# Windowed attention on eight cores: 64-row by 32-column matmul tiles for single heads, two shared PSUM banks, one copy of the turned keys

### What does this kernel compute?

```python
# HEADS = 16, DIM_HEAD = 64, WINDOW = 32, DIM = 128, DEPTH = 6, 256 tokens for each core
def local_attention(q, k, v):
    bq = q.reshape(b, h, nw, w, d)                      # nw = 8 windows of w = 32 tokens
    bk2, bv2 = look(k), look(v)                         # each window beside the window before it
    sim = einsum('bhwie,bhwje->bhwij', bq, bk2) * 8.0   # 32 x 64 scores for each head and window
    sim = where(mask, -max, sim)
    return einsum('bhwij,bhwje->bhwie', softmax(sim), bv2)

x = _layernorm(x0)
y = ffn stack of x:
for i in range(DEPTH):
    x = attn_layer(shift_tokens(x), Wqkv[i], q_scale[i], k_scale[i], Wo[i]) + x
    x = ffn_layer(shift_tokens(x), ln_g[i], ln_b[i], W1[i], b1[i], W2[i], b2[i]) + x
return x0 + block_attention(layernorm(x0)) + x
```

### What does the change do?

- A score matmul now handles one head and one window: 64 rows by 32 columns of weights, 64 moving columns. There are twice as many. Even heads (rows 0 to 63) go to one PSUM bank and odd heads (rows 64 to 127) to the other. The mixes are done in the same way.
- Scores (columns 0 to 255) and mixes (columns 256 to 511) share these two banks. So the matmuls wait for the last VectorE reader of both kinds: the mask and scores of half 1 are followed by the mixes of half 0, which now wait until the scores of half 1 have been read (`shifted`).
- The mask is two bf16 matmuls of 256 columns in place of one of 512. For half 1 it stands directly ahead of the scores, one stage later in the program.
- `kT` holds the turned keys once: one 128x512 copy in place of two 64x512.
- No zero blocks: the memsets of `k2`, seven of the eight slots of `v2`, and ScalarE's zeroing copies (two at the start, three in stage 1) go.

```diff
-        k2 = sb("k2", [P, 2, 2, 2, TILES * PAIRS * 2, WINDOW])
+        kT = sb("kT", [P, 2, 2, TILES * PAIRS * 2, WINDOW])
-        v2 = sb("v2", [P, WINDOWS, 2, 2, HALF // 2])
+        v2 = sb("v2", [P, WINDOWS, 2, HALF // 2])
-        score_bank, mix_bank, ffn_bank, stat_bank = (bank(n) for n in ("score", "mix", "ffn", "stats"))
+        attn_banks = ctx.enter_context(nc.psum_tensor("attn", [P, 2, 512], F32))
+        ffn_bank, stat_bank = bank("ffn"), bank("stats")
+        SCORES, MIXES = slice(0, HALF // 2), slice(HALF // 2, HALF)
...
-                    to = par * 2 * WINDOW + w % 2 * WINDOW
+                    to = par * DIM_HEAD + w % 2 * WINDOW
...
-            nc.gpsimd.memset(v2[:, 0:V2_POOL], 0.0).then_inc(v2_zeroed, 1)
-            nc.gpsimd.memset(k2[:, 1], 0.0).then_inc(k2_zeroed[1], 1)
+            nc.gpsimd.memset(v2[:, 0], 0.0).then_inc(v2_zeroed, 1)
...
-                    for par in range(2):
-                        rows = slice(par * DIM_HEAD, (par + 1) * DIM_HEAD)
-                        nc.scalar.activation(
-                            by_window(k2[rows, h, par])[:, t * 2 * PAIRS:(t + 1) * 2 * PAIRS],
-                            turn_bank[0][rows, :].rearrange("p (n o k) -> p n o k", o=2, k=WINDOW),
-                            COPY).then_inc(k2_ready[h], 1)
+                    nc.scalar.activation(by_window(kT[:, h])[:, t * 2 * PAIRS:(t + 1) * 2 * PAIRS],
+                                         turn_bank[0][:, :].rearrange("p (n o k) -> p n o k", o=2, k=WINDOW),
+                                         COPY).then_inc(kT_ready[h], 1)
...
-                if s == 1:
-                    first_zeros()
...
-                    nc.vector.tensor_reduce(peak[:, h], heads(score_bank[:, :]), AX.X, ALU.max).then_inc(peak_done[h], 1)
+                    nc.vector.tensor_reduce(peak[:, h].rearrange("q (e p) -> q e p", e=2), of_bank(attn_banks[:, :, SCORES]),
+                                            AX.X, ALU.max).then_inc(peak_done[h], 1)
...
-            nc.vector.memset(k2[:, 0], 0.0).then_inc(k2_zeroed[0], 1)
...
-            def mask(u, h):
+            def attended(u, h, i):
+
+                if live(u):
+                    pe.wait_ge((shifted, normed)[i - PROBS][h], u + 1)
+
+            def mask(u, h, after):
 
                 if live(u):
-
-                    wait_chunk_before(pe, shifted, u, h)
+                    attended(*after)
...
-                    nc.tensor.matmul(score_bank[:, :], ident16[:, :], windows16[:, u % TILES].rearrange("p h j -> p (h j)"),
-                                     start=True, stop=False, skip_group_check=True)
+                    for e in range(2):
+                        nc.tensor.matmul(attn_banks[:, e, SCORES], ident16[:, :],
+                                         windows16[:, u % TILES].rearrange("p h j -> p (h j)"),
+                                         start=True, stop=False, skip_group_check=True)
...
                 for p in range(PAIRS):
-                    for w in range(TWIN):
-                        rows = slice(w * WINDOW, (w + 1) * WINDOW)
-                        last = nc.tensor.matmul(score_bank[rows, p * P:(p + 1) * P], qT[:, h, p, rows],
-                                                window_keys(t, w, h, p),
-                                                start=False, stop=True, skip_group_check=True)
+                    for e in range(2):
+                        for w in range(TWIN):
+                            rows = slice(w * WINDOW, (w + 1) * WINDOW)
+                            last = nc.tensor.matmul(attn_banks[rows, e, p * DIM_HEAD:(p + 1) * DIM_HEAD],
+                                                    qT[head_rows(e), h, p, rows], window_keys(t, w, h, p)[head_rows(e)],
+                                                    start=False, stop=True, skip_group_check=True)
                 last.then_inc(scored[h], 1)
...
-                wait_chunk_before(pe, normed, u, h)
-                if u == 0:
-                    pe.wait_ge(pT0_ready, 1)
+                attended(*after)
                 for p in range(PAIRS):
-                    for w in range(TWIN):
-                        rows = slice(w * WINDOW, (w + 1) * WINDOW)
-                        last = nc.tensor.matmul(mix_bank[rows, p * P:(p + 1) * P], pT[:, h, p, rows],
-                                                v2[:, t * TWIN + w, :, h, p * DIM_HEAD:(p + 1) * DIM_HEAD],
-                                                start=True, stop=True, skip_group_check=True)
+                    at = HALF // 2 + p * DIM_HEAD
+                    for e in range(2):
+                        for w in range(TWIN):
+                            rows = slice(w * WINDOW, (w + 1) * WINDOW)
+                            last = nc.tensor.matmul(attn_banks[rows, e, at:at + DIM_HEAD], pT[head_rows(e), h, p, rows],
+                                                    v2[head_rows(e), t * TWIN + w, h, p * DIM_HEAD:(p + 1) * DIM_HEAD],
+                                                    start=True, stop=True, skip_group_check=True)
                 last.then_inc(mixed[h], 1)
...
             for s in range(UNITS + 2):
+                mask(s - 2, 1, (s - 2, 0, PROBS))
                 score(s - 2, 1)
                 project(s - 1, 0, Q, (s - 2, 1, V))
                 if s == 2:
                     first_mix()
-                mix(s - 2, 0)
-                if s > 1:
-                    mask(s - 1, 0)
+                mix(s - 2, 0, (s - 2, 1, PROBS))
                 turn_probs(s - 2, 1, (s - 2, 0, PROBS))
                 project(s - 1, 1, K, (s - 1, 0, K))
-                mix(s - 2, 1)
+                mix(s - 2, 1, (s - 2, 0, MIXED))
...
                 widen_values(s - 2)
+                mask(s - 1, 0, (s - 2, 1, MIXED))
...
-                mask(s - 1, 1)
                 turn_keys(s - 1, 1, (s - 1, 1, Q))
```

More of the change, by code:

```diff
@@ L39 @@
 CROSSES = 2
-V2_POOL, V2_ACT = 3, 2
 GUESS = float(0x5F3759DF)
@@ L120, in layers_kernel @@
         windows = sb("windows", [P, TILES, 2 * WINDOW])
-        windows16 = sb("windows16", [P, TILES, CHEADS, 2 * WINDOW], BF16)
+        windows16 = sb("windows16", [P, TILES, PAIRS, 2 * WINDOW], BF16)
         blocks = sb("blocks", [P, P])
@@ L183, in layers_kernel @@
         turn_bank = [bank("turn0"), bank("turn1")]
-        score_bank, mix_bank, ffn_bank, stat_bank = (bank(n) for n in ("score", "mix", "ffn", "stats"))
+        attn_banks = ctx.enter_context(nc.psum_tensor("attn", [P, 2, 512], F32))
+        ffn_bank, stat_bank = bank("ffn"), bank("stats")
+        SCORES, MIXES = slice(0, HALF // 2), slice(HALF // 2, HALF)
         STAT = slice(NF * P, (NF + 1) * P)
-        first_bank, first_var = (stat_bank, mix_bank), (ffn_bank, score_bank)
+        first_bank, first_var = (stat_bank, attn_banks[:, 0]), (ffn_bank, attn_banks[:, 1])
         def sems(names):
@@ L196, in layers_kernel @@
             "loaded_x loaded_centring loaded_ident loaded_windows loaded_vectors loaded_rotary loaded_scales loaded_first")
-        mean_set, zeroed, v2_zeroed, v2_rest_zeroed, copied16 = sems(
-            "mean_set zeroed v2_zeroed v2_rest_zeroed copied16")
-        k2_zeroed, = pairs("k2_zeroed")
+        mean_set, zeroed, v2_zeroed, copied16 = sems("mean_set zeroed v2_zeroed copied16")
         loaded_wqkv0 = sems("loaded_wk0 loaded_wq0 loaded_wv0")
@@ L221, in layers_kernel @@
         v_crossed, = sems("v_crossed")
-        k_turned, q_turned, k2_ready, qT_ready = pairs("k_turned q_turned k2_ready qT_ready")
+        k_turned, q_turned, kT_ready, qT_ready = pairs("k_turned q_turned kT_ready qT_ready")
         scored, peak_done, shifted, probs_ready = pairs("scored peak_done shifted probs_ready")
@@ L263, in window_keys, with head_rows, of_bank, bank_order @@
             even, odd = sorted((at(own), at(other)))
-            return k2[:, h].rearrange("p e o n k -> p e (o n) k")[:, :, even:odd + 1:odd - even]
+            return kT[:, h].rearrange("p o n k -> p (o n) k")[:, even:odd + 1:odd - even]
+        def head_rows(e):
+            return slice(e * DIM_HEAD, (e + 1) * DIM_HEAD)
+        def of_bank(ap):
+            return ap.rearrange("q e (p d) -> q e p d", d=DIM_HEAD)
+        def bank_order(ap):
+            return ap.rearrange("q (p e d) -> q e p d", e=2, d=DIM_HEAD)
         def by_tile(ap):
@@ L328, in move @@
                 for par in range(2):
-                    to = par * 2 * WINDOW + w % 2 * WINDOW
+                    to = par * DIM_HEAD + w % 2 * WINDOW
                     values = vn[w * WINDOW:(w + 1) * WINDOW, t, par:par + 1].rearrange("k o h c -> k o (h c)")
-                    sp.dma_start(v2[to:to + WINDOW, first:first + n, par].rearrange("k s h c -> k s (h c)"),
+                    sp.dma_start(v2[to:to + WINDOW, first:first + n].rearrange("k s h c -> k s (h c)"),
                                  values.broadcast_to([WINDOW, n, HALF])).then_inc(done, 16)
@@ L350, in _ @@
                     at_least(sp, mixed[h], u - TILES + 1)
```

(47 more changed lines are left out.)

### Where does the old version spend its time?

How to read it: one execution, slowest core, us unless ns; L and a number is a source line. 1 busy time by engine, 2 the same in 40 slices (tenths; PEclk the granted TensorE clock), 3 DMA queues, 4 the chain that set the end, 5 groups by cost and what they waited for, 6 DMA issues and landing times. The chain is left out here.

```text
span 290.1 us, 7631 instructions; the slowest of 8 cores (284.1 to 290.1 us)
## 1 busy us (share of the span) xinstructions
PE 253.6 (87%) x2647; PEld 180.5 (62%) x2670; DVE 216.4 (75%) x562; ACT 195.9 (68%) x354; POOL 164.0 (57%) x182
## 2 busy tenths in 40 slices
PE   3676997999899899899899999998998998997664
PEld 3234666667667667567577576667577576676453
DVE  3488892797896897896897887887977987976312
ACT  4047767868768769768768678588588588577223
POOL 8367463558556558466467467575665665464000
PEclk9999997999999999999999999999999999999777
DMA  5962460791501792302785105745005406006000
GB/s 116 232 201 62 104 204 1 151 298 63 130 0 22 180 284 67 92 2 56 161 274 116 39 2 116 189 189 129 21 0 129 151 0 145 4 1 139 3 0 9
DMA packets 14294, 29.63 MB, mean 102 GB/s; under 512 B 2864, under 2 KB 5040, under 8 KB 14256
## 3 DMA queue, kind: packets, MB, share of 16 engines
q1 hardware_dynamic: 13392, 28.65, 37.9%
q10 hardware_dynamic: 864, 0.49, 0.8%
HBM read 17.20 MB, written 0.13 MB: 60 GB/s over the span
## 5 line engine op out<-in xcount | busy, mean ns | idle before, releaser
L931 PE MATMUL proj<-wqkv,x_attn 128*128 128x512 f32 x144 | 81.5, 649 | 7.6 <-ACT sq L484 4.2
L408 POOL TENSOR_TENSOR rcos<-rcos,rsin 128x512 f32<-128x512 f32 x24 | 30.4, 1269 | 33.6 <-DVE rcos L687 33.6
L484 ACT ACTIVATE sq<-proj 128x512 f32<-128x512 f32 x48 | 28.6, 597 | 28.4 <-PE proj L931 13.6
L914 PE MATMUL turn<-ident,qkr 128*128 128x128 f32 x192 | 30.4, 282 | 9.7 <-POOL qkr L415 8.1
L431 POOL TENSOR_TENSOR rcos<-rcos,rsin 128x512 f32<-128x512 f32 x24 | 30.5, 1271 | 10.9 <-DVE rcos L687 10.9
L424 POOL TENSOR_TENSOR rsin<-q_raw,tables 128x512 f32<-128x512 f32 x24 | 30.5, 1271 | 9.4 <-ACT q_raw L491 9.4
L514 ACT ACTIVATE k<-turn 64x512 f32<-64x512 f32 x48 | 28.4, 591 | 10.2 <-PE turn L914 9.6
L415 POOL TENSOR_TENSOR qkr<-rcos,rnorm 128x512 f32<-128x512 f32 x24 | 25.1, 1044 | 17.6 <-issue 15.4
L931 PEld LDWEIGHTS proj<-wqkv,x_attn 128*128 128x128 f32 x144 | 22.8, 199 | 16.7 <-issue 16.1
L673 DVE TENSOR_REDUCE ssum<-sq 128x16 f32<-128x1024 f32 x24 | 29.3, 1220 | 4.9 <-ACT sq L484 4.6
L687 DVE TENSOR_TENSOR rcos<-proj,tables 128x512 f32<-128x512 f32 x48 | 32.7, 682 | 0.2 <-ACT q_raw L491 0.2
(11 more groups left out here) (111 smaller groups left out, 456.1 us busy)
## 6 DMA issues: line engine op xcount, KB each, us to landing
v<-vn SPq DMA_DIRECT2D x72, 128.0 KB, 2.4
wqkv<-in_Wqkv_dram SPq DMA_DIRECT2D x11, 768.0 KB, 10.3
wo<-in_Wo_dram SPq DMA_DIRECT2D x6, 512.0 KB, 6.8
v<-vn SPq DMA_DIRECT2D x36, 64.0 KB, 2.0
w<-in_W_dram SPq DMA_DIRECT2D x6, 341.0 KB, 6.8
w<-in_W_dram SPq DMA_DIRECT2D x6, 192.0 KB, 7.9
wqkv<-in_Wqkv_dram SPq DMA_DIRECT2D x3, 256.0 KB, 9.0
rotary<-in_rotary_dram ACTq DMA_DIRECT2D x1, 256.0 KB, 4.3
```

What stands on the lines that cost most here:

```text
L408: nc.gpsimd.tensor_tensor(rcos[:, h, K], rcos[:, h, K], rsin[:, h, K], ALU.add).then_inc(k_added[h], 1)
L484: nc.scalar.activation(sq[:, h, i], proj_bank[i][:, :], ACT.Square).then_inc(squared[i][h], 1)
L914: return nc.tensor.transpose(out, in_, ident[:, :])
L931: nc.tensor.matmul(proj_bank[h if i == V else i][:, :], x_attn[:, tokens(u)], wqkv[:, layer(u) % 2, h, i], start=True, stop=True).then_inc ...
```

### How fast was the old version?

| what | before |
|---|---|
| median of 3 runs | 293.44 us (293.24 to 293.44) |
| profiled execution | 292.24 us, span of its slowest core 290.1 us |
| TensorE matmuls busy | 253.6 us, 87% of the span |
| VectorE busy | 216.4 us, 75% |
| ScalarE busy | 195.9 us, 68% |
| GpSimd busy | 164.0 us, 57% |
| score matmuls (128x32 weights, 128 columns) | 768 records, 25.9 us busy |
| mix matmuls (128x32 weights, 128 columns) | 768 records, 26.2 us busy |
| ScalarE copies of the turned keys (64x512) | 48, 28.4 us busy, mean 591 ns |

### What did the forecast say?

TensorE, its matmuls busy 87% of the span, was taken to bound the kernel where the change acts. 12 x (0.8 + 0.1 - 0.55) = 4.2, plus 2, is about 6 us saved: 287.5 us, range 279 to 298.

### Did it help?

Slower: a run takes 3.4% more time than it did.

The changed kernel takes 302.68 us (median of 4 executions, 301.61 to 308.08) against 293.34 us before (median of 4, 291.88 to 293.44). The ratio is 1.034, 95% interval 1.030 to 1.038: 3.4% slower, where 287.5 us was forecast and the range ended at 298. The profiled execution of the changed kernel is the longest of its four.

What follows compares the result with a forecast made beforehand.

Steps and rivals of the forecast that it cites:

- Shorter score and mix matmuls: TensorE's score and mix stages: 64 records' starts span 0.65 us for 0.85; 0.2 us off, four times a unit, 0.8 us.
- The masks: TensorE's masks, split into two matmuls: 0.05 us added a unit.
- The new wait: Mixes of half 0 wait for the subtraction, ending at 163.45 us; they began at 162.96 us: 0.5 us added a unit.
- The zeroing copies: ScalarE's three zeroing copies, 2.93 us, delay the variance TensorE waits for: 2 us saved once, with the start.
- ScalarE's saved key copy: ScalarE is freed of one 0.59 us key copy in each half, mostly slack: 0.1 us saved a unit.
- strongest other way: Row halves take turns or issue costs more: no matmul saving, shared banks add 0.55 us a unit; 299 us; slower 0.23.

### Why was the prediction wrong?

The forecast was 287.5 us, about 6 us less than before. The kernel took 302.68 us, 9.3 us more.

**What was left out made the loss: how TensorE's instructions arrive.** The prediction priced the doubled score and mix instructions only by the time to issue them and put the supply of instructions at nothing. The change doubles them, so TensorE needs 34 blocks of instructions in place of 22. When a block is due while weights fill the DMA engines (78% busy and more in the 3 us ahead of 33 of the 34 stops of 0.9 us or more on the eight cores), it comes late, and TensorE stops for up to 4 us in the middle of a group, with a cause that no semaphore names. Each of these 34 stops ends 1.3 to 1.6 us behind a packet of the instruction queue, and the places where they stand lie multiples of 256 instructions apart. Unnamed idle time grew from 0.6 us on nearly every core to between 4.7 and 15.8 us (mean 0.9 and 10.8 us), and the mean span of the cores by 8.4 us. The granted clock was at 0.50 for 3.4 us or more behind 17 of the 18 stops of over 2 us; in such a stretch a pair of projection matmuls took 2.02 us for 1.02. Device time is that of the slowest core, so the unluckiest core decides. Two trials show it. The old kernel with each score and mix matmul merely split in two took 303.68 us, with the same 34 blocks and the same kind of stops. And with most weight transfers cut, the changed kernel took 294.23 us and the old one 291.52 us: the difference fell from 9.3 to 2.7 us with the transfers (in ratios to the kernel before on the same chip, from 1.034 to 1.007), although these cost the old kernel next to nothing (without them it took 0.998 of its time, interval 0.995 to 1.001). The page "Runtime: NRT & Kernel Launch" of the Trainium skill, section "Instruction fetch mechanics", says that an engine's instructions are refilled in blocks of 16 KiB by a queue of their own and that crossing into the next is mostly hidden. The size agrees (34 packets, 0.56 MB, 16 KB each). The cost doesn't: hidden in the old kernel but for one stop of 2.1 us on one core, up to 4 us a block in this one, and the measurement decides.

**Shorter score and mix matmuls: right in size, in part by luck.** The forecast was 0.65 us from the first start of a stage's 64 records to the last, for 0.85 us of 32 records. Measured are 0.64 us for 0.81 us, and the next stage comes 0.22 us sooner, for 0.2 us forecast. But 0.65 us was a choice between 0.43 us (row halves that run together), 0.85 us (row halves that take turns) and 0.75 us (12 ns of issue for a load and a matmul). No run shows those 12 ns: a record takes 10 ns on average, and 29 of the 64 start within the first 0.22 us. With all 128 rows in each record, the old kernel's split stage of as many records and columns took 0.94 to 0.95 us from first to last start. That points to row halves that overlap in part, though no run varies this alone.

**The masks: mis-sized.** The forecast had 0.05 us a unit for masks split in two. The mask of half 1 had run in the time in which TensorE waited for GpSimd's keys, where it cost next to nothing: from the last group of the feed-forward to the turn of these keys it was 1.26 us with the mask between and is 1.22 us without. Now it stands ahead of the scores and takes 0.31 us there, and the mask of half 0 another 0.31 us. Part of this is given back, since nothing now stands between the mixes and the next turn (0.77 us from one to the other for 1.28 us, of which 0.24 us is the shorter mixes).

**The new wait: the mechanism right, its price not 0.5 us.** The mixes of half 0 now wait for the subtraction that reads the scores of half 1. The forecast gave this 0.5 us a unit, the distance from the old start of the mixes to the end of the subtraction. In the profiled unit, from the start of the projection to the mixes it is 1.82 us now and was 1.05 us: 0.77 us more, because the first matmul starts 0.15 us behind the end of the subtraction and the reads of the scores began about 0.1 us later behind the projection's start than before. But later waits in the unit get shorter in return. Put alone into the old kernel, this wait made every undisturbed unit 0.35 us longer (20.90 and 21.83 us for 20.56 and 21.48), about 4 us in all, and the kernel took 297.12 and 298.44 us, for 291.91 us. It is real, but the changed kernel keeps all of it when the transfers are cut, and is then only 2.7 us slower.

**The zeroing copies: about right.** Without them 2 us were to go. TensorE's wait for the variance fell from 1.9 to 0.4 us, and from the scores of half 1 of the first unit to those of the second it was 23.6 to 24.9 us in the old kernel with the transfers cut, and is 22.4 and 22.6 us on the two cores of the changed one that have the least unnamed idle time. What ScalarE's saved key copy gives, 0.1 us a unit in the forecast, no run shows by itself.

Together the terms that the prediction named do gain: with the transfers cut, an undisturbed unit of the changed kernel takes 20.37 and 21.31 us in turn for 20.55 and 21.48 us. That is nearly 0.2 us a unit, 2 us in all, where the sum had 0.35 us and 4.2 us. So the named terms come to about 4 us of gain with the zeroing copies, an estimate from these numbers, where the sum had 6 us; the loss stands beside them and is larger. With the transfers cut, the stops that remain near 40 us, where one layer's projection weights are still loaded in full, use up the gain: the mean span of the eight cores is 288.1 us for 288.2 us, with a mean of 4.1 us of unnamed idle time for 0.6 us. The prediction's strongest other way ended at 299 us, by row halves that take turns and dearer issue. The direction was that way's, but not its cause.

Three things stay open. How the late block is held up inside the DMA engines (its place behind other packets, or a request made late) isn't shown by any run. Nor do the runs separate the number of instructions from how fast they are used up: a stage now takes 128 weight loads and matmuls in 0.79 us, where it took 64 in 1.01 us. And not every stop needs both the larger number and the bulk transfers: the old kernel had one of 2.1 us on one core, and the changed one with the transfers cut had one of 1.1 us where no full weights were loaded. The loss of 9 us appeared only with both.

### What carries over to other kernels?

Count the instructions of the engine that sets the pace as a cost of their own. Splitting matmuls into small tiles can shorten the array's work, but in a long unrolled program every 250 or so weight loads and matmuls are another block to fetch (34 blocks for 8,460 here), and the fetch shares the DMA engines with the weights. To see what a change does without the stops, compare units that have none. Look in the profile for idle time by "issue" in the middle of a group, and set it beside the DMA share of the microseconds ahead of it and the packets of the instruction queue; to tell it from everything else, split one matmul in two in the old kernel, or cut the transfers in both.

### What did the runs show of the hardware?

- A block of instructions that came late let TensorE go on 1.3 to 1.6 us behind the end of its packet (38.1 to 39.0 us, go-on at 40.4 us), in each of the changed kernel's 34 stops of 0.9 us or more. 17 of the 18 stops of over 2 us were followed by 3.4 us or more at a granted clock of 0.50, so that they cost TensorE more than their own length.
- From the first start to the last, 64 records of 64 rows by 32 columns with 64 moving columns, in two row halves, took 0.64 us. As many records with all 128 rows (the split in the old kernel) took 0.94 to 0.95 us, and half as many of twice the moving columns 0.81 us.
